# Rows normalised and routed in the leading steps, one table of tasks, the task between the pairs of scores, the product with v of the last step behind

## The chip, the cores and the metric

The kernel runs on one core of a Trainium2 chip. The metric is the device time of one execution in microseconds. The engines named are TensorE (PE in the rows, PEld its weight loads), VectorE (DVE), ScalarE (ACT), GpSimd (POOL) and SyncE (SP), whose queue issues most transfers. Each works through its own queue in order; semaphores join them.

## The reference, cut to what matters

The input x has 16 batches of 512 positions of 128 numbers. All weights are float32.

```
xn = layernorm(x)                                  # (16, 512, 128), no scale or shift
qkv = xn @ Wqkv + bqkv                             # 16 heads of 8
q, k = q*emb + rotate_half(q)*emb, k*emb + rotate_half(k)*emb    # emb: 4 sines, 4 cosines
att = softmax(q k^T / sqrt(8)) v  @ Wout + bout    # per batch and head, 512 x 512 scores
logits = silu(xn @ rw1) @ rw2                      # 16 experts
p = softmax(logits over the 512 positions); per batch and expert the 32 largest are kept,
    weights divided by their sum
y = (silu(xe @ w1) * (xe @ w2)) @ w3               # xe: the 32 chosen rows of each batch
out = x + att + (y * weight, added into its rows)
```

## The kernel before, in words

*Rows first.* For each of the 16 batches ("rows" in the code) x is loaded (`load_x`), VectorE takes mean and variance (`statistics`), GpSimd takes the power -0.5 and normalises (`layer_norm`), TensorE turns the four 128 x 128 blocks (L493), ScalarE copies the turned row to xT, TensorE multiplies with rw1 (L499), ScalarE and VectorE make the silu (L705, L805), TensorE multiplies with rw2 (L485), ScalarE halves the logits and stores them to DRAM. Normalised rows go to `xn_rows`, turned rows to `xT_dram`. The logits are then loaded again with 128 pairs of batch and expert on the partitions, twice. VectorE finds the 32 largest in four rounds of eight (`next_eight`: max, max_index, match_replace, L890 to L895), for the first half beside the last rows, for the second half behind the leading maxima.

*Attention.* q and k are projected (L514, two passes of 32-bit operands), multiplied with emb and split into three bfloat16 parts on GpSimd (`split_qk`, ten operations for a batch), stored and loaded back as stacks: 48 rows that make a score with close to 32-bit precision in one bfloat16 matmul. The stacks are held in three slots. Each score is computed twice. `score_for_max` (L536) has the queries on the partitions, and VectorE takes each row's maximum (L845). When 32 maxima of a chunk (half a batch) are there, the task "c" turns them (L526), ScalarE and VectorE split them into two bfloat16 parts (L721, `low_part` L850), and SP writes them as rows 49 and 50 of the q stack (`move_cmax`). `score_for_exp` (L549) then gives the turned score less the maximum, ScalarE takes the exp (L787) into probsT, and `times_v` (L561) multiplies with v and a column of ones: eight matmuls for four heads, added up over four steps into the one bank PV. After each group of four steps ScalarE copies PV to oT (`save_oT`, L741), SP stores it (`store_oT`), and once a batch the denominators are loaded, inverted and spread, GpSimd normalises and the task "o" multiplies with Wout.

*Steps.* There are 16 steps for a batch, 256 in all. Each step has four pairs, j = 0 to 3, of one score for the maxima of the step `LEAD` = 12 ahead and one score for the exp of this step. Scores for maxima go through three PSUM banks (SM), those for exps through three others (ST); one bank (MISC, `misc`) serves all tasks. TensorE's order in a step is: pairs 0 and 1, `times_v` of the step two back, pairs 2 and 3, the task. ScalarE and VectorE do their part of a step's task behind their first operation of the next step (`if j == 0: task(b, s - 1)`), and ScalarE copies PV behind its fourth exp of the steps 1 modulo 4. In front of step 0, 48 scores for maxima run by themselves.

*Tasks.* `TASK_AT` gives a batch's 13 tasks their steps: q and k two batches ahead (1, 2), v one ahead (3), c0 (4), the expert's xe (turned gathered rows), gate0, value0, gate1, value1 (5, 6, 7, 9, 10), o of the batch before (11), c1 (12), y0 and y1 (13, 14). Expert b is computed in batch b. A task on TensorE waits until the bank is free again (`start_task`: `misc_free`). The bank is freed by ScalarE for q, k, v, xe, o and y, and by VectorE for gate (L943, behind ScalarE's tanh L769, into `gated`), for value (L947, into `hT`) and for c (L850).

Of the kernel before, what the change touches and what calls it, by code (L numbers as in the profile page):

```python
# [35 lines left out]
PROLOGUE = ["bias", "q", "k", "v", "q1", "k1", "c", "route"]  # L36
TASK_AT = {1: "q", 2: "k", 3: "v", 4: "c0", 5: "xe", 6: "gate0", 7: "value0", 9: "gate1", 10: "value1", 11: "o",
           12: "c1", 13: "y0", 14: "y1"}
SPLIT_STEPS = 10


def has_task(b, name):

    if name in ("q", "k"):
        return b + 2 < NB
    if name in ("v", "c1"):
        return b + 1 < NB
    return name != "o" or b > 0


TASK_NO = {(None, name): n for n, name in enumerate(PROLOGUE)}
for _b in range(NB):
    for _name in TASK_AT.values():
        if has_task(_b, _name):
            TASK_NO[_b, _name] = len(TASK_NO)
LAST_TASK = len(TASK_NO)


def v_task(b):
    return TASK_NO[(None, "v") if b == 0 else (b - 1, "v")]  # L60


def qk_task(b, n):
    return TASK_NO[(None, ("q", "k")[n] + "1" * b) if b < 2 else (b - 2, "qk"[n])]

# [26 lines left out]
def attention_and_experts(nc, x, Wqkv, bqkv, Wout, bout, rw1, rw2, w1, w2, w3, table, fill, out):  # L92
# [11 lines left out]
    logits_dram = nc.dram_tensor("logits_dram", (B * E, S), F32).ap()  # L104
# [4 lines left out]
    with ExitStack() as ctx:  # L109
# [15 lines left out]
        rw2_sb = sb("rw2_sb", [P, E])  # L125
# [8 lines left out]

        xT = sb("xT", [P, 4, S])
        stats = sb("stats", [P, 2, T, 6])
        mean = sb("mean", [P, 2, T])
        apart = sb("apart", [P, 2, T])
        var_in = sb("var_in", [P, 2, T])
        pace = sb("pace", [P, 1])  # L140
        var_eps = sb("var_eps", [P, 2, T])
        minus_half = sb("minus_half", [P, T])
        rstd = sb("rstd", [P, 2, T])
        rt = sb("rt", [P, 2, S])
        rh = sb("rh", [P, 2, S])
        lg = sb("lg", [E, 2, S])
# [26 lines left out]
        xt = probsT[:, 0:4, :].rearrange("p a (t d) -> p a t d", t=T)  # L173
        xn = probsT[:, 4:8, :].rearrange("p a (t d) -> p a t d", t=T)
# [13 lines left out]
        xe = sb("xe", [P, S])  # L188
        th = sb("th", [P, S])
        gated = sb("gated", [P, S])  # L190
        hT = sb("hT", [P, NF, S])
        y_raw = sb("y_raw", [P, T, D])
        ys = sb("ys", [P, T, D])
# [3 lines left out]
        misc = psum[:, MISC, :]  # L197

        consts_in = sem("consts_in")
        weights_in = sem("weights_in")  # L200
        ones_set = sem("ones_set")
        v_ones_set = sem("v_ones_set")
        half_set = sem("half_set")
        paced = sem("paced")
        fill_in = sem("fill_in")
        wqk_made = sem("wqk_made")
        x_in = [sem(f"x_in{n}") for n in range(4)]
        ln_step = sem("ln_step")
        var_made = sem("var_made")
        rstd_made = sem("rstd_made")  # L210
        xn_made = sem("xn_made")
        xT_done = sem("xT_done")
        xT_kept = sem("xT_kept")
# [4 lines left out]
        lg_done = sem("lg_done")  # L218
        lg_made = sem("lg_made")
        xn_out = [sem(f"xn_out{n}") for n in range(4)]  # L220
        xT_out = [sem(f"xT_out{n}") for n in range(4)]
        lg_out = [sem("lg_out0"), sem("lg_out1")]
# [39 lines left out]
        def through(b, par, per=DMA):  # L262

            return (b - par) * (per // 2) + per

        def before(b, par, per=DMA):

            return (b - par) * (per // 2)

        def among_first(b, number):  # L270

            return isinstance(b, int) and b < number

        def is_row(b, number):

            return isinstance(b, int) and b == number

# [4 lines left out]
        def phase1(body, b=None):  # L282

            for u in range(4):
                body(u if b is None else b + u, u % 2, u)

        def ahead(b, u):

            return b * (DMA // 4) + (DMA - u * (DMA // 4))

        block = ctx.enter_context(nc.Block())
        N_CONSTS, N_WEIGHTS = 4, 4
# [3 lines left out]
        def _(sp):  # L296
            def load_x(b, u):

                after(sp, xn_made, b - 3)
                sp.dma_start(xt[:, u], rows[bass.ds(b * S, S), :].rearrange("(t p) d -> p t d", p=P)  # L300
                             ).then_inc(x_in[u], DMA)

            def store_row(b, par, u):


                after(sp, xn_made, b + 1)
                sp.dma_start(xn_rows[bass.ds(b * S, S), :].rearrange("(t p) d -> p t d", p=P), xn[:, u]
                             ).then_inc(xn_out[u], DMA)
                after(sp, xT_made, b + 1)
                sp.dma_start(xT_dram[bass.ds(b * P, P), :], xT[:, u]).then_inc(xT_out[u], DMA)  # L310

            load_x(0, 0)
            sp.dma_start(consts[:], table).then_inc(consts_in, DMA)
            sp.dma_start(rw1_sb[:], rw1).then_inc(consts_in, DMA)
            sp.dma_start(rw2_sb[:], rw2).then_inc(consts_in, DMA)
            sp.dma_start(bout_all[:], bout.rearrange("(a d) -> a d", a=1).broadcast_to([P, D])).then_inc(consts_in, DMA)
            load_x(1, 1)
            sp.dma_start(wqkv[:], Wqkv).then_inc(weights_in, DMA)
            sp.dma_start(bias_row[:], bqkv.rearrange("(a d) -> a d", a=1)).then_inc(weights_in, DMA)
# [3 lines left out]
            load_x(2, 2)  # L323
            load_x(3, 3)

            def store_parts(b):

                if b >= 2:
                    sp.wait_ge(stacks_in[(b - 2) % SLOTS], 4 * DMA * ((b - 2) // SLOTS + 1))
                for n in range(2):  # L330
                    sp.wait_ge(split_step, SPLIT_STEPS * b + SPLIT_STEPS - 1 + n)
# [20 lines left out]
            def first_rows(b, par, u):  # L352
                store_row(b, par, u)
                load_x(b + 4, u)

# [8 lines left out]

            set_one_rows()
            phase1(first_rows, 0)
            phase1(first_rows, 4)
            store_parts(0)
            sp.dma_start(out_rows, rows).then_inc(out_in, DMA)
            phase1(first_rows, 8)  # L370

            def load_logits(t):

                after_all(sp, lg_out, DMA * (t + 1) * B // 4)
                sp.dma_start(router[:, t], logits_dram.rearrange("(t p) s -> t p s", p=P)[t]).then_inc(lg_in[t], DMA)

            def last_rows(b, par, u):
                store_row(b, par, u)
                if u == 0:
                    load_logits(0)  # L380
                elif u == 1:
                    fill_stacks(0)

            phase1(last_rows, B - 4)
            for n, w in enumerate((w1, w2)):
                sp.dma_start(w12[:, 0, n, :], w[0]).then_inc(w_in[0], DMA)
            sp.dma_start(w3_sb[:, 0], w3[0].rearrange("(f p) d -> p f d", p=P)).then_inc(w_in[0], DMA)

            load_logits(1)

            def load_xT(b):
                sp.dma_start(xT[:, b % 4], xT_dram[b * P:(b + 1) * P, :]).then_inc(xT_in[b % 4], DMA)


            sp.wait_ge(hid_done, B)
            after_all(sp, xT_out, DMA * B // 4)
            for b in range(1, 4):
                load_xT(b)
            store_parts(1)
            fill_stacks(1)  # L400

            def move_cmax(chunk, no):

                b, half = divmod(chunk, 2)
                sp.wait_ge(misc_free, no + 1)
                for r in range(2):
                    for part in range(2):
                        row = HALF * r + SCORE_ROWS + part
                        sp.dma_start(
                            q_stack[row:row + 1, b % SLOTS, 4 * half:4 * half + 4, :].rearrange(  # L410
                                "p a (m q) -> p (a m) q", m=KB),
                            cmax[16 * r:16 * r + 16, chunk % 2, part, :]).then_inc(cmax_in[chunk % 2], DMA)
# [28 lines left out]

            move_cmax(0, TASK_NO[None, "c"])

            for b in range(B):
                par = b % 2
                if b > 0:
                    store_oT(b - 1, 1 - par, 3)
                    load_den(b - 1, 1 - par)
                if b + 1 < B:
                    if b > 0:  # L450
                        sp.wait_ge(misc_done, TASK_NO[b - 1, "y1"] + 1)
                    for n, w in enumerate((w1, w2)):
                        sp.dma_start(w12[:, 1 - par, n, :], w[b + 1]).then_inc(w_in[1 - par], DMA)
# [25 lines left out]
        def _(pe):  # L479
# [93 lines left out]
            def first_rows(b, par, u):  # L573
# [14 lines left out]
                elif b == 3:  # L588
                    project_v(3, 0)
# [523 lines left out]
```

## Time and profile before

| | |
|---|---|
| median of the runs | 952.66 us (3 runs, 952.03 to 954.25) |
| profiled execution | 954.89 us, its span 953.1 us |
| mean granted TensorE clock | 0.939 |
| busy TensorE, VectorE, ScalarE, GpSimd | 829.9, 753.3, 674.3, 460.8 us |
| first pair of scores of both kinds | 156.2 us |
| last product with v | ends at about 924.4 us |

Times in the rows are microseconds from the span's start. In a timeline row stand start, length, engine, line and operation, output and input, the count, and in brackets the idle time in front with what ended it. Equal neighbours are merged into one row; a matmul's length reaches from its issue to its modelled end, so the next one can start before it.

### The profile page before, as it was taken

How to read it: one execution, taken by the hardware profiler on the slowest of the kernel's cores; microseconds unless marked ns; L12 is line 12 of the kernel's file. 1: busy time of each engine (PE TensorE's matmuls, PEld its weight loads, DVE VectorE, ACT ScalarE, POOL GpSimd, SP SyncE). 2: the span in 40 equal slices, each digit the busy share in tenths (PEclk: the TensorE clock that was granted, in tenths of full speed). 3: DMA queues.
4: the chain of work that ended last, by engine and by line, in shares of the span. 5: the costliest groups of instructions: out<-in, count | busy, mean ns of one | idle time of the engine just before them, and what ended most of it. 6: DMA issues, size and time to landing. Idle time of an engine off the chain costs nothing.

```text
span 953.1 us, 14918 instructions
## 1 busy us (share of the span) xinstructions
PE 829.9 (87%) x5034; PEld 239.5 (25%) x5034; DVE 753.3 (79%) x1394; ACT 674.3 (71%) x1322; POOL 460.8 (48%) x443
## 2 busy tenths in 40 slices
PE   5766494999999999999999999999999999999870
PEld 2221010222223232322222322232223232323220
DVE  5435498898989898989898989898989898999400
ACT  1323103888888888888888888888888888888860
POOL 7977212436463636363636373727273637233232
PEclk9878555999999999999999999999999999999995
DMA  5598460435656565555555556565646464631222
GB/s 160 156 313 221 117 160 13 109 55 139 93 141 92 142 90 143 91 137 96 136 98 130 102 123 109 126 106 124 109 111 124 92 130 97 124 71 21 42 28 40
DMA packets 99869, 107.47 MB, mean 113 GB/s; under 512 B 18565, under 2 KB 84614, under 8 KB 96646
## 3 DMA queue, kind: packets, MB, share of 16 engines
q1 hardware_dynamic: 79570, 93.41, 40.4%
q0 software_dynamic: 19712, 12.59, 11.4%
q8 instruction: 40, 0.66, 0.3%
q10 hardware_dynamic: 512, 0.53, 0.2%
q14 instruction: 35, 0.29, 0.1%
HBM read 58.24 MB, written 51.90 MB: 116 GB/s over the span
## 4 chain that ended last, share of the span: by engine, by line
PE 59%; DVE 21%; ACT 6%; POOL 5%; issue 4%; DMA 3%; SPq 0%; POOLq 0%; ACTq 0%; DVEq 0%
PE psum L561 19%; DVE mx L845 16%; PE psum L536 14%; PE psum L549 6%; PE psum L635 6%; PE psum L514 4%; PE psum L641 4%; ACT probsT L787 4%; POOL probsT L981 3%; DVE gated L943 2%; PE psum L569 2%; PE psum L519 2%; ACT th L769 2%; DMA logits_dram<-lg 1%; POOL rstd L987 1%
## 5 line engine op out<-in xcount | busy, mean ns | idle before, releaser
L845 DVE TENSOR_REDUCE mx<-psum 128x1 f32<-128x512 f32 x1024 | 644.0, 682 | 73.0 <-PE psum L536 72.7
L787 ACT ACTIVATE probsT<-psum 128x512 f32<-128x512 f32 x1024 | 565.5, 600 | 130.0 <-PE psum L549 126.2
L536 PE MATMUL psum<-k_stack,q_stack 48*128 48x512 bf16 x1024 | 337.5, 396 | 24.3 <-DVE mx L845 20.2
L549 PE MATMUL psum<-q_stack,k_stack 50*128 50x512 bf16 x1024 | 318.8, 386 | 1.3 <-ACT probsT L787 1.2
L561 PE MATMUL psum<-probsT,v_ones 128*32 128x512 f32 x2048 | 273.6, 606 | 4.8 <-ACT oT L741 3.0
L536 PEld LDWEIGHTS psum<-k_stack,q_stack 48*128 48x128 bf16 x1024 | 70.3, 94 | 384.5 <-DVE mx L845 367.7
L1030 POOL DMA_INDIRECT out_dram<-ys,idx_all x64 | 101.4, 1584 | 19.2 <-issue 14.6
L1044 POOL TENSOR_TENSOR att_sum<-att,bout_bv 128x512 f32<-128x512 f32 x16 | 20.3, 1268 | 151.4 <-ACT att L746 151.4
L635 PE MATMUL psum<-xe,w 128*128 128x512 f32 x128 | 72.0, 645 | 5.6 <-DVE gated L943 3.4
L1018 POOL DMA_INDIRECT xg<-xn_rows,idx_all x64 | 62.5, 976 | 19.8 <-issue 19.8
L1040 POOL TENSOR_TENSOR onorm<-num,rden_all 128x512 f32<-128x512 f32 x16 | 20.3, 1271 | 106.8 <-DMA rden_all<-rden_dram 106.8
L549 PEld LDWEIGHTS psum<-q_stack,k_stack 50*128 50x128 bf16 x1024 | 66.4, 94 | 18.2 <-ACT probsT L787 15.3
L1024 POOL TENSOR_TENSOR ys<-y_raw,w_all 128x512 f32<-128x512 f32 x16 | 16.5, 1034 | 109.7 <-ACT y_raw L774 109.7
L561 PEld LDWEIGHTS psum<-probsT,v_ones 128*32 128x32 f32 x2048 | 41.7, 108 | 90.4 <-issue 84.0
L981 POOL TENSOR_SCALAR probsT<-probsT,mean,rstd 128x128 f32<-128x128 f32 x64 | 50.0, 793 | 1.7
L1003 POOL TENSOR_TENSOR full<-raw,consts 128x512 f32<-128x512 f32 x32 | 40.2, 1278 | 19.4 <-ACT raw L668 19.1
L514 PE MATMUL psum<-xT,wqk 128*128 128x512 f32 x60 | 36.6, 694 | 9.0 <-DMA xT<-xT_dram 8.3
L943 DVE SCALAR_TENSOR_TENSOR gated<-th,psum 128x512 f32<-128x512 f32 x32 | 22.0, 688 | 25.7 <-ACT th L769 25.7
L741 ACT COPY oT<-psum 128x512 f32<-128x512 f32 x64 | 38.0, 593 | 1.2 <-PE psum L561 1.2
L641 PE MATMUL psum<-w_sb,hT 128*128 128x128 f32 x256 | 37.1, 288 | 0.0
L1008 POOL TENSOR_TENSOR rest<-full,split 128x512 f32<-128x512 f32 x32 | 36.2, 1147 | 0.0
L1012 POOL TENSOR_TENSOR split<-rest,split 128x512 bf16<-128x512 f32 x32 | 36.2, 1147 | 0.0
(91 smaller groups left out, 559.3 us busy)
## 6 DMA issues: line engine op xcount, KB each, us to landing
stack_dram<-split SPq DMA_DIRECT2D x32, 384.0 KB, 3.9
q_stack<-stack_dram SPq DMA_DIRECT2D x32, 384.0 KB, 6.1
k_stack<-stack_dram SPq DMA_DIRECT2D x32, 384.0 KB, 9.2
stack_dram<-split SPq DMA_DIRECT2D x32, 256.0 KB, 4.1
o_dram<-oT SPq DMA_DIRECT2D x256, 18.0 KB
probsT<-in_L_attn_x_dram SPq DMA_DIRECT2D x16, 256.0 KB, 3.3
xn_rows<-probsT SPq DMA_DIRECT2D x16, 256.0 KB, 3.4
xT_dram<-xT SPq DMA_DIRECT2D x16, 256.0 KB, 2.2
```

Of the source, the lines that this page charges most:

```text
L514: nc.tensor.matmul(misc, wqk[:, n, :], xT_of(b), start=True, stop=True).then_inc(misc_done, 1)
L536: nc.tensor.matmul(psum[:, SM[n % 3], :], q_stack[rows, b % SLOTS, a, m * P:(m + 1) * P], k_stack[rows, b % SLOTS, a, :], start=True, stop ...
L549: nc.tensor.matmul(psum[:, ST[m % 3], :], k_stack[rows, b % SLOTS, a, i * P:(i + 1) * P], q_stack[rows, b % SLOTS, a, :], start=True, stop ...
L561: last = nc.tensor.matmul(psum[32 * j:32 * j + 32, PV, :], v_ones[:, b % 2, i, head(g, j)[2], :], probsT[:, 4 * (step % 3) + j, :], start= ...
L635: nc.tensor.matmul(misc, w12[:, par, n, f * P:(f + 1) * P], xe[:], start=True, stop=True).then_inc(misc_done, 1)
L641: last = nc.tensor.matmul(misc[:, t * P:(t + 1) * P], hT[:, f, t * P:(t + 1) * P], w3_sb[:, par, f, :], start=(f == 0), stop=(f == NF - 1))
L787: nc.scalar.activation(probsT[:, 4 * (step % 3) + j, :], psum[:, ST[m % 3], :], ACT.Exp, scale=SCALE).then_inc(exp_done, 1)
L845: nc.vector.tensor_reduce(mx[:, chunk % 2, at:at + 1], psum[:, SM[n % 3], :], AX_X, ALU.max).then_inc(max_done, 1)
L943: nc.vector.scalar_tensor_tensor(gated[:], th[:], 1.0, misc, ALU.add, ALU.mult).then_inc(misc_free, 1)
L981: last = nc.gpsimd.tensor_scalar(xn[:, u, t, :], xt[:, u, t, :], mean[:, par, t:t + 1], rstd[:, par, t:t + 1], ALU.subtract, ALU.mult)
L1018: nc.gpsimd.indirect_dma_start(xg[:, b % 2, t, :], None, xn_rows, bass.IndirectOffsetOnAxis(ap=idx_all[:, b * T + t:b * T + t + 1], axis=0 ...
L1030: nc.gpsimd.indirect_dma_start(out_rows, bass.IndirectOffsetOnAxis(ap=idx_all[:, b * T + t:b * T + t + 1], axis=0), ys[:, t, :], None, com ...
```

## The change

One table of tasks by step (`schedule`) takes the place of prologue list and `TASK_AT`. It begins at step -12, so that tasks run beside the leading maxima. Experts no longer belong to batches: their 112 tasks are spread evenly over the free steps from 24 to 247. A task that has the same engines as before keeps its operations.

```
+FFN_FROM = 24
+FFN_TO = LAST - 8
+
+
+def schedule():
+
+    at = {-9: ("q", 2), -8: ("k", 2), -6: ("v", 1)}
+    for g in range(4):
+        at[4 * g - 11] = ("l", g)
+    for b in range(1, NB):
+        if b > 2:
+            at[16 * (b - 2) + 1] = ("q", b)
+            at[16 * (b - 2) + 2] = ("k", b)
+        if b > 1:
+            at[16 * (b - 1) + 3] = ("v", b)
+        at[16 * b + 11] = ("o", b - 1)
+    for chunk in range(2 * NB):
+        at[8 * chunk - 4] = ("c", chunk)
+    at[FFN_FROM - 3] = ("route", 0)
+    experts = [(name, e) for e in range(16) for name in ("xe", "gate0", "value0", "gate1", "value1", "y0", "y1")]
+    free = [step for step in range(FFN_FROM, FFN_TO) if step not in at]
+    for n, task in enumerate(experts):
+        at[free[n * len(free) // len(experts)]] = task
+    return at
+
+
...
```

Read out, steps 112 to 127 hold: value0, q, k, v, c, none, gate1, value1, y0, none, y1, o, c, xe, gate0, none, and 128 begins with value0. In the leading steps stand the logits of four batches each ("l", steps -11, -7, -3, 1), q and k of batch 2 (-9, -8), v of batch 1 (-6) and c of chunks 0 and 1 (-4, 4). The routed lists are turned in step 21.

TensorE's loop is now this one; `hidden_row` is the product with rw1, `turn_row` the turning of one batch's normalised row:

```
+            for step in range(-LEAD, LAST):
+                for j in range(4):
+                    if step + LEAD < LAST:
+                        score_for_max(step + LEAD, j)
+                    if step >= 0:
+                        score_for_exp(step // 16, step % 16, j)
+                    elif j == 1:
+                        turn_row(step + LEAD + 4)
+                    if j == 1:
+                        task(step)
+                if step <= 0:
+                    hidden_row(step + LEAD + 3)
+                if step >= 1:
...
+                    times_v((step - 1) // 16, (step - 1) % 16 // 4, (step - 1) % 4)
```

ScalarE does its part of the task behind its third exp of the same step, and copies PV where it did:

```
+                    if j == 0 and step <= 1:
+                        router_tanh(step + LEAD + 2)
+                    if j == 2:
+                        task(step)
+                    if j == 1 and step < 0:
+                        save_xT(step + LEAD + 4)
+                        if step < -1:
+                            layer_norm(step + LEAD + 5)
+                    if j == 3 and step % 4 == 1 and step >= 4:
+                        save_oT((step - 2) // 16, (step - 2) % 16 // 4)
```

VectorE's part stays behind the first maximum of the next step, and the router's rounds come in:

```
+            for step in range(-LEAD, LAST):
+                for j in range(4):
+                    if step + LEAD < LAST:
+                        maximum(step + LEAD, j)
+                    if j == 0:
+                        task(step - 1)
+                    if j == 3 and step % 16 == 4 and step >= 16:
+                        invert_den(step // 16 - 1)
+                    if j == 1 and step <= 1:
+                        hidden(step + LEAD + 2)
+                for t in range(2):
+                    if step in TOP_AT[t][0:4]:
+                        next_eight(t, TOP_AT[t].index(step))
+                    elif step == TOP_AT[t][4]:
+                        weights(t)
...
+TOP_AT = ((-3, -1, 1, 3, 5), (7, 9, 11, 13, 15))
```

Rows. x is loaded into its own tiles `xt` (batches 0 to 3) and into probsT (4 to 15). VectorE takes the statistics of all rows before the leading steps; GpSimd makes mean, variance and power for groups of rows (`spread`, groups of 1, 3, 4, 4, 4 rows). VectorE normalises row 0, ScalarE the others (`layer_norm`, four activations of 128 x 128 with scale and bias). Batches 0 and 1 are projected into banks of their own before the leading steps and split by VectorE (`split_first`, five operations for q and five for k), stored and loaded as stacks; the first leading step waits for the stacks of batch 0. Rows 4 to 15 are turned, copied, multiplied with rw1 and stored in the leading steps -12 to -1. Logits of four batches go to one bank and from there by transfers inside SBUF to the router's tile, without DRAM. xT of batches 0 to 3 stays in place.

SP works through the steps as well: the maxima rows are moved by two transfers of larger pieces in place of four, in the step behind the c task; `store_parts` and `fill_stacks` of batch b + 2 stand in steps 8 and 9 of batch b, those of batch 2 in step -5; x is copied to the output in 16 pieces in steps 0 to 15 (before, in one transfer among the rows). GpSimd's split, gathers and adds stand behind the step of their task.

## Rows read from the trace of the kernel before

**Rows 1.** Windows by stage: length, busy PE, PEld, DVE, ACT, POOL, clock, DMA share, GB/s

```profile
0.00:25.00 25.00, 13.06 (x28) 5.88 (x28) 13.34 (x80) 4.83 (x8) 18.93 (x28) 1.00 0.54 163
...
156.00:884.00 728.00, 697.42 (x4600) 199.42 (x4598) 653.40 (x1080) 605.68 (x1189) 356.36 (x324) 0.99 0.54 107
```

**Rows 2.** Timeline of TensorE, products with v (L561), scores (L536) and a task (L635)

```profile
408.50 1.06 PE L561 MATMUL psum<-probsT,v_ones 128*32 128x512 f32 x8
...
409.49 0.39 PE L536 MATMUL psum<-k_stack,q_stack 48*128 48x512 bf16 x1
...
411.12 0.39 PE L536 MATMUL psum<-k_stack,q_stack 48*128 48x512 bf16 x1
...
411.66 1.06 PE L561 MATMUL psum<-probsT,v_ones 128*32 128x512 f32 x8
...
419.90 0.39 PE L536 MATMUL psum<-k_stack,q_stack 48*128 48x512 bf16 x1
...
420.44 1.06 PE L561 MATMUL psum<-probsT,v_ones 128*32 128x512 f32 x8
...
422.22 1.13 PE L635 MATMUL psum<-xe,w 128*128 128x512 f32 x2 [0.17 <-DVE gated L943]
...
423.81 1.07 PE L561 MATMUL psum<-probsT,v_ones 128*32 128x512 f32 x8
...
426.73 1.07 PE L561 MATMUL psum<-probsT,v_ones 128*32 128x512 f32 x8
...
459.66 1.06 PE L561 MATMUL psum<-probsT,v_ones 128*32 128x512 f32 x8
```

**Rows 3.** TensorE and ScalarE around PV's copy; last, who waited for line 741

```profile
879.10 1.06 PE L561 MATMUL psum<-probsT,v_ones 128*32 128x512 f32 x8
...
880.10 0.39 PE L536 MATMUL psum<-k_stack,q_stack 48*128 48x512 bf16 x1
...
881.59 1.06 PE L561 MATMUL psum<-probsT,v_ones 128*32 128x512 f32 x8
...
884.75 1.07 PE L561 MATMUL psum<-probsT,v_ones 128*32 128x512 f32 x8 [0.60 <-ACT oT L741]
...
880.55 2.06 ACT L787 ACTIVATE probsT<-psum 128x512 f32<-128x512 f32 x4 [0.43 <-PE psum L549]
...
884.01 0.59 ACT L741 COPY oT<-psum 128x512 f32<-128x512 f32 x1
...
  PE psum L561: 3.0, 6
```

**Rows 4.** Timeline of VectorE around a gate task

```profile
420.33 0.69 DVE L845 TENSOR_REDUCE mx<-psum 128x1 f32<-128x512 f32 x1 [0.31 <-PE psum L536]
421.48 0.69 DVE L943 SCALAR_TENSOR_TENSOR gated<-th,psum 128x512 f32<-128x512 f32 x1 [0.46 <-ACT th L769]
422.08 2.48 DVE L845 TENSOR_REDUCE mx<-psum 128x1 f32<-128x512 f32 x4
```

**Rows 5.** The page's group of the gate's product on VectorE

```profile
L943 DVE SCALAR_TENSOR_TENSOR gated<-th,psum 128x512 f32<-128x512 f32 x32 | 22.0, 688 | 25.7 <-ACT th L769 25.7
```

**Rows 6.** Half clock: window of the leading maxima; rounds of eight; products at that clock

```profile
112.00:144.00 32.00, 29.52 (x51) 5.10 (x51) 28.36 (x48) 2.04 (x7) 9.21 (x10) 0.50 0.50 119
...
147.17 0.70 DVE L890 MAX8 vals<-left 128x8 f32<-128x512 f32 x1
...
149.49 0.70 DVE L890 MAX8 vals<-left 128x8 f32<-128x512 f32 x1
...
161.52 2.07 PE L514 MATMUL psum<-xT,wqk 128*128 128x512 f32 x2
...
164.49 1.94 PE L561 MATMUL psum<-probsT,v_ones 128*32 128x512 f32 x8
```

**Rows 7.** DMA issues: size, median us from issue to landing

```profile
stack_dram<-split SPq DMA_DIRECT2D x32, 384.0 KB, 3.9
...
k_stack<-stack_dram SPq DMA_DIRECT2D x32, 384.0 KB, 9.2
```

More of the change, by code:

```diff
@@ L33 @@
 NB = 16
-PROLOGUE = ["bias", "q", "k", "v", "q1", "k1", "c", "route"]
-TASK_AT = {1: "q", 2: "k", 3: "v", 4: "c0", 5: "xe", 6: "gate0", 7: "value0", 9: "gate1", 10: "value1", 11: "o",
-           12: "c1", 13: "y0", 14: "y1"}
 SPLIT_STEPS = 10
[L42 to L55, printed above, removed]
+LAST = 16 * NB
+FFN_FROM = 24
[19 more added lines that the diff above has]
+    return at
+TASKS = schedule()
+STEP_OF = {task: step for step, task in TASKS.items()}
+TASK_NO = {("v", 0): 0}
+for _step in sorted(TASKS):
+    TASK_NO[TASKS[_step]] = len(TASK_NO)
 LAST_TASK = len(TASK_NO)
[L59 to L64, printed above, removed]
 def head(g, j):
@@ L320, in _ @@
+            for b in range(1, 4):
+                load_x(b)
             sp.dma_start(bv[:], bqkv[2 * D:3 * D].rearrange("(h d a) -> d h a", d=HD, a=1),
@@ L363, in set_one_rows, with move_cmax @@
                     ).then_inc(fill_in, DMA)
[L365 to L402, printed above, removed]
-                b, half = divmod(chunk, 2)
[L405 to L412, printed above, removed]
+            def move_cmax(chunk):
+                b, half = divmod(chunk, 2)
+                sp.wait_ge(misc_free, TASK_NO["c", chunk] + 1)
+                for part in range(2):
+                    sp.dma_start(
+                        q_stack[SCORE_ROWS + part::HALF, b % SLOTS, 4 * half:4 * half + 4, :],
+                        cmax[:, chunk % 2, part, :]).then_inc(cmax_in[chunk % 2], DMA)
             def store_oT(b, par, g):
@@ L605, in _ @@
-            start_task(TASK_NO[None, "route"])
-            for n in range(4):
-                last = nc.tensor.transpose(misc[0:CAP, n * P:(n + 1) * P], route_in[:, n, :], ident)
-            last.then_inc(misc_done, 1)
-            def task(b, s):
-                par = b % 2
-                name = TASK_AT.get(s)
-                if (b, name) not in TASK_NO:
+            pe.wait_ge(wqk_made, 2)
+            for n in range(2):
+                last = nc.tensor.matmul(psum[:, BIAS, n:n + 1], bqk_row[0:1, n, :], one[0:1, 0:1], start=True, stop=True)
@@ new lines, in _ @@
+            last.then_inc(bias_done, 1)
+            pe.wait_ge(consts_in, DMA)
+            turn_row(0)
+            first_qk(0)
+            turn_row(1)
+            first_qk(1)
+            project_v(TASK_NO["v", 0], 0)
+            pe.wait_ge(weights_in, DMA * N_WEIGHTS)
+            pe.wait_ge(wqk_made, 3)
+            nc.tensor.matmul(psum[:, BIAS, P:P + D], bv_wide[:], wo[:], start=True, stop=True).then_inc(bias_done, 1)
+            turn_row(2)
+            hidden_row(0)
+            turn_row(3)
@@ new lines, in hidden, with statistics @@
+                if b >= 4:
+                    dve.wait_ge(misc_done, TASK_NO["l", b // 4 - 1] + 1)
+                nc.vector.scalar_tensor_tensor(rh[:, b % 4], rt[:, b % 2], 1.0, psum[:, HIDDEN[b % 2], :], ALU.add,
+                                               ALU.mult).then_inc(rh_made, 1)
+            def statistics(first, end):
+                for b in range(first, end):
+                    dve.wait_ge(x_in[b], DMA)
+                    for t in range(T):
+                        last = nc.vector.bn_stats(stats[:, b, t, :], x_of_row(b)[:, t, :])
+                    last.then_inc(stats_made, 1)
@@ L996, in split_qk @@
+            def split_qk(b):
+                for at in range(SPLIT_STEPS):
                     k, n = divmod(at, 2)
@@ L1057, in _ @@
[L1057 to L1073 removed]
+                sums[0] += 1
```

766 lines of the change are left out of this document (387 added, 379 removed).

## The prediction

> **What bounds the kernel now.** I read the windows by stage first. Of the span of 953.1 us 156 lie before the first pair of scores, 728 are steps with both kinds of score [rows 1], 41 steps without maxima and 28 lie behind. In the large stage TensorE is busy 697 of 728 us at full clock, VectorE 653, ScalarE 606: TensorE is next to full, VectorE close behind. In the stretch up to 156 us none is full, and the clock is half in its last third [rows 6].
>
> Then the timeline of TensorE, where the period is to be seen: the product with v (eight matmuls, called V here) starts at 411.66 and, 16 steps later, at 459.66 [rows 2]: 48.0 us, 3.0 a step. A step without a task lasts 2.49 us (879.10 to 881.59, [rows 3]), one with a task of four-pass matmuls 3.16 (408.50 to 411.66, [rows 2]), others 3.13 or 3.14. Its parts are V 0.99 (to 409.49), two pairs and the task 1.63 (to 411.12), two pairs 0.54 (to 411.66): TensorE without a gap. The value step is 3.37 (420.44 to 423.81) [rows 2].
>
> **The order inside a step.** Before: pair, pair, V, pair, pair, task. After: pair, pair, task, pair, pair, V. TensorE's work is the same; what matters is who hands what back, and when. TensorE runs its matmuls in order, so a wait at V or at a task holds all later scores.
>
> *V waits for the bank.* PV is one bank. The first V of each group of four steps waits until ScalarE has copied the last group out (L559, L741), and ScalarE still does that at step 1 modulo 4, behind its fourth exp. Before, the group's last V stood in the middle of that step and the next in the middle of the following one: four pairs and a task between, so the wait cost 3.0 us in 6 places in all [rows 3]. After, the group's last V ends a step 0 modulo 4 and the next V ends step 1 modulo 4, behind the fourth pair whose exp the copy has to follow. Its length, from V's last end: the exp starts 0.45 us after its pair (880.10 to 880.55), each next 0.487 later (four in 2.06 less one of 0.60, over three), the copy, at 884.01, takes 0.59 and V starts 0.15 behind it, at 884.75 [rows 3]. Empty step: 0.45 + 4 x 0.487 + 0.59 + 0.15 = 3.14 us until V, against 1.49 now (880.10 to 881.59): +1.65. Step with a task: the third pair starts at 1.62 (409.49 to 411.12), so 1.62 + 0.45 + 0.49 + 0.49 (the task's ScalarE operation, as long as an exp) + 0.49 + 0.59 + 0.15 = 4.28 against 2.17: +2.1. With the task on VectorE alone (value) +1.62. Read from the new table, steps 24 to 243 have 55 such places: 12 q, 15 gate or xe, 9 value, 8 y, 11 empty: 35 x 2.1 + 9 x 1.62 + 11 x 1.65 = 106 us. Nothing hides it: while V waits no pair is issued, and the three banks of either kind hold only work that is done by then.
>
> *The task waits for VectorE.* gated and hT free the task bank. VectorE does them, as before, behind the first maximum of the next step. Before, the next task was at that step's end, two pairs and V later: 0.17 us of idle at 422.22 [rows 2]. After, it follows the second pair. The maximum starts 0.43 after its pair (419.90 to 420.33), the operation 0.60 later (as 421.48 to 422.08), the next task 0.74 behind its start (421.48 to 422.22) [rows 2, 4]: 1.77 against 0.54 at which TensorE is ready, +1.22. What goes is VectorE's wait for the tanh, 25.7 us in 32 places [rows 5]; but it lies within value steps of 3.37 that return only 0.2 each, and the new wait is six times that. In steps 24 to 243, 49 gates and values have a task right behind them (experts are 8 of 16 steps, no longer kept apart): 49 x 1.22 = 60 us. 12 have an empty step behind, with a fifth operation for VectorE in it: 2.92 as now (423.81 to 426.73, [rows 2]) for 2.49, 0.43 each, 5 us. A c step is held by the maxima; its low_part then comes behind a maximum that is late by 0.4: 1.35 against 0.54, +0.8 where a task follows, 20 times: 16 us.
>
> **The loop, summed.** Steps 24 to 243: 161 tasks x 3.15 + 59 others x 2.49 = 654; with 106 + 60 + 5 + 16 it is 841 us, 3.8 a step. Before, the same steps are 220 x 3.0 = 660.
> Steps 0 to 23: 5 x 3.15 + 19 x 2.49 = 63; V's wait three times 1.65 and twice 2.1, 9; one c wait, 0.8; two rows of the router, 2. The rounds of eight, now inside, are 2.32 us each of VectorE (147.17 to 149.49) [rows 6]: four lie where it is full, 9.3; two lie behind steps in which V waits and show 0.65 each; weights and routed list 2.5. Sum 88.
> Steps 244 to 255: 9 x 2.4 + 3 x 2.85 + 5.5 of V's waits = 36. Together 965 us, against 768 (156.2 to 924.4).
>
> **The lead-in.** What goes: rows paced by GpSimd's normalisation; the round trips of logits and xT; maxima alone at half clock, and 12 us of top-8 with TensorE idle [rows 6]. What comes: the first stacks need rows and weights in, some 1.5 MB at 163 GB/s [rows 1], 11 us; mean and power 3, norm, turn, copy and q, k about 5; then ten operations of split_first at some 0.65 on VectorE behind the statistics of rows 4 and 5: until 23.5. Parts 3.9 and stacks up to 9.2 us to landing [rows 7], with issue: first pair at 36. Then twelve steps. TensorE per step at full clock: four scores 0.9, turn 0.6, task 1.08, hidden 1.06 = 3.6; VectorE 4 x 0.6 + 0.6 = 3.0. SP stands behind store_parts(2) in step -5, and the copy of x to the output leaves this stretch. I take 4.7 a step, since the first ones run at half clock, four scores in 1.7, twice their time at full clock, and 2.07 for each of the other products [rows 6]: 56, step 0 at 92. Bounds: 12 x 3.6 behind 30 is 73; 12 x 7.1 behind 36 is 121.
>
> **Behind the last V**: copy, den, rden, onorm, product, output: 28.7 us (924.4 to 953.1), unchanged; only the expert's add is gone from it.
>
> Sum: 92 + 965 + 28.7 = 1086 us of span, against 953.1. The profiled execution took 954.89, 1.8 above its span; the median of the runs is 952.66, 0.2% under it. So 1086 + 1.8 - 2.2 = 1085.
>
> GpSimd and SP: per 16 steps GpSimd has two splits' ten operations, four gathers, four adds and two sums, some 26 of now 61 us; none of its new places in the step order is short. SP passes c at its step and may stand at step 8 for the split; the maxima row is due three steps after c. I cost both at nothing; were SP late by the whole of a store, 3.9 us for each of 14 rows, +55.
>
> **Rivals.**
> 1. *One of the two waits is not there.* Without V's waits (120) the time is 965, without the task's (81) 1004. Against: both follow from the order in each queue.
> 2. *Both are taken up, and it gets faster.* If the engines drift so that ScalarE's copy and VectorE's operation are done when TensorE arrives, 1085 - 120 - 81 = 884. It decides from the point where ScalarE has a full step of distance. For: now neither wait shows. Against: st has three banks, so a fourth exp can't be ahead of its own pair. Break-even needs 132 of the 201 us hidden.
> 3. *The clock falls.* With 1.2 to 2.1 us of gaps TensorE is busy some 3.0 of 3.8 us. Rows show the half clock in 112 to 144 us with TensorE paced by the maxima, and 0.99 over the full stage [rows 1], where the gaps are all below 1 us. At half clock a task step is 1.7 + 1.94 + 2.07 = 5.7 (164.49 and 161.52, [rows 6]), 2.5 more: one step in eight at half clock costs 30 x 2.2, about 66: 1150; all, some 1550.
> The Trainium skill, "TensorE: Matmul & The Clock Gate", section "HAM oscillation — how this bites in real kernels", says that waits recurring between bursts of matmuls can return the array to its half clock each time. By that rule this change would pay again in the loop, rival 3; by the rows alone I leave the clock full.
> 4. *No change*: lead-in and loop cancel; needs a loop of 832.
>
> **How the numbers follow.** Forecast 0.76, one wait missing 0.07, both 0.07, clock 0.08, cancel 0.02. Within the forecast: lead-in -19 to +29, each V wait +-0.3 (+-19), each task wait +-0.3 (+-15), SP up to +55, so 1045 to 1130. The range takes in the run without the task's wait, 1004, and one in eight steps at half clock: 1003 to 1150. 0.2% (1.9 us) is about what a measurement can tell from no change. Faster 0.08 (rival 2 and half of 4), same 0.01, slower 0.91.
>
> **What would show it.** V idle 1.6 to 2.2 us on ScalarE's oT copy in some 63 places; L635 and other tasks idle 1.2 us on gated or hT in some 50; gated without its wait for th; TensorE's busy share in the loop down from 96% to below 80%; per 16 steps some 61 us; step 0 near 92 us at L549's first matmul. I am wrong if the first V of a group starts right behind its fourth pair, or if the lead-in is beyond 120 us, or the clock row shows less than 1.0 in the loop.

## The result and the profile after

The changed kernel takes 1219.82 us in the median of 4 runs (1212.92 to 1234.36), the kernel before 952.35: a ratio of 1.278, 95% interval 1.271 to 1.285. One of the four executions, 1234.36 us, counts as slow, being over 1.5% above the fastest; it is left out of the ratio and of the comparisons below, where the changed kernel stands at 1217.0. The profiled execution took 1212.92 us, its span is 1211.1. The forecast was 1085 with a range to 1150: the direction is right, the size is not, 135 us are missing.

The page of the changed kernel, three groups of TensorE and VectorE's maxima (line, engine, operation, tiles, count, then busy time and mean, then idle time in front and its releaser), and the clock by slices of 30 us, in tenths:

```profile
L871 DVE TENSOR_REDUCE mx<-psum 128x1 f32<-128x512 f32 x1024 | 657.6, 684 | 345.8 <-PE psum L537 344.5
...
L566 PE MATMUL psum<-probsT,v_ones 128*32 128x512 f32 x2048 | 317.7, 696 | 115.0 <-ACT oT L739 115.0
...
L631 PE MATMUL psum<-xn,w 128*128 128x512 f32 x128 | 84.8, 749 | 38.2 <-DVE xn L937 19.5
...
L637 PE MATMUL psum<-w_sb,xt 128*128 128x128 f32 x256 | 41.8, 313 | 15.0 <-DVE xt L941 10.4
...
PEclk8587878788899988899898889998887789798875
```

VectorE now waits 346 us for scores; before it was 73. TensorE's products with v wait 115.0 us for ScalarE's copy of PV, where 3.0 were shown in [rows 3]. Gate, value and y tasks (L631, L637) wait for VectorE's operations. And the clock, full in every slice of the steps before, now goes up and down to the end.

Windows of the changed kernel, as in [rows 1]: up to the first pair of step 0, and steps 24 to 243, whose edges are the products with v of steps 22 and 242, which stand at the ends of steps 23 and 243:

```profile
0.00:116.00 116.00, 59.80 (x203) 23.29 (x205) 69.10 (x171) 46.10 (x101) 34.20 (x67) 0.75 0.76 192
...
215.00:1138.00 923.00, 732.41 (x4243) 196.97 (x4245) 607.11 (x984) 556.62 (x1091) 337.50 (x300) 0.88 0.40 81
```

Step 0 begins at 116 us, not at 156. Steps 24 to 243 last 923 us (923.2 from V to V) at a mean clock of 0.88; from the same V to the same V it was 658 before, at 1.00 (window of TensorE alone, kernel before):

```profile
232.00:890.00 658.00, 630.14 (x4197) 1.00 0.55 110
```

The two waits are to be seen one by one. TensorE's timeline of the changed kernel:

```profile
501.53 2.08 PE L637 MATMUL psum<-w_sb,xt 128*128 128x128 f32 x8 [1.16 <-DVE xt L941]
...
504.51 1.94 PE L566 MATMUL psum<-probsT,v_ones 128*32 128x512 f32 x8
...
511.66 1.06 PE L566 MATMUL psum<-probsT,v_ones 128*32 128x512 f32 x8
...
515.80 1.07 PE L566 MATMUL psum<-probsT,v_ones 128*32 128x512 f32 x8 [1.58 <-ACT oT L739]
...
527.62 1.10 PE L513 MATMUL psum<-xT,wqk 128*128 128x512 f32 x2 [1.25 <-DVE xn L937]
...
531.38 1.70 PE L566 MATMUL psum<-probsT,v_ones 128*32 128x512 f32 x8 [2.13 <-ACT oT L739]
```

511.66 to 515.80 is an empty step 1 modulo 4: V starts 3.14 us after the last V's end (its next pair is at 512.66), 1.58 of it idle. 531.38 is one with a task: 2.13 idle. The q task at 527.62 waits 1.25 for a gate's product on VectorE (the profile calls gated xn and hT xt, since the expert's tiles lie in those of the rows). Rows 501.53 and 504.51 show the third thing: a y task of 2.08 and a V of 1.94 us, nearly twice the 1.06 to 1.16 of full clock, behind a wait at V of 1.56 us (until 498.77) and the task's own of 1.16.

What ScalarE did at 515: four exps, then the copy, and V starts behind it.

```profile
513.11 2.07 ACT L783 ACTIVATE probsT<-psum 128x512 f32<-128x512 f32 x4 [0.31 <-PE psum L554]
...
515.04 0.62 ACT L739 COPY oT<-psum 128x512 f32<-128x512 f32 x1
```

And VectorE at 526: the maximum, and only then the operation that frees the task bank (the task starts at 527.62).

```profile
526.18 0.69 DVE L871 TENSOR_REDUCE mx<-psum 128x1 f32<-128x512 f32 x1 [0.25 <-PE psum L537]
...
526.79 0.68 DVE L937 SCALAR_TENSOR_TENSOR xn<-xn,psum 128x512 f32<-128x512 f32 x1
```

### The profile page after: what moved, and what is told of

Same layout as the page of the kernel before. It is cut to its first block, busy times and chain, and to the rows that moved or that the text cites. A ratio compares the mean times of both kernels' runs of the same rounds, so it can differ in the third digit from the quotient of the medians.

```text
span 1211.1 us, 14744 instructions
## 1 busy us (share of the span) xinstructions
PE 904.9 (75%) x5034; PEld 246.9 (20%) x5034; DVE 755.6 (62%) x1307; ACT 689.8 (57%) x1365; POOL 398.1 (33%) x389
## 4 chain that ended last, share of the span: by engine, by line
PE 61%; DVE 17%; ACT 11%; issue 4%; DMA 4%; SPq 1%; POOL 1%; ACTq 0%; POOLq 0%; DVEq 0%
PE psum L566 22%; PE psum L537 14%; DVE mx L871 12%; PE psum L631 7%; PE psum L554 5%; ACT probsT L783 5%; PE psum L637 3%; PE psum L513 3%; ACT oT L739 3%; PE psum L574 2%; DVE xt L941 2%; PE psum L518 1%; DVE xn L937 1%; PE psum L488 1%; DMA probsT<-in_L_attn_x_dram 1%
## 5 line engine op out<-in xcount | busy, mean ns | idle before, releaser
L566 PE MATMUL psum<-probsT,v_ones 128*32 128x512 f32 x2048 | 317.7, 696 | 115.0 <-ACT oT L739 115.0
L537 PE MATMUL psum<-k_stack,q_stack 48*128 48x512 bf16 x1024 | 352.8, 425 | 40.8 <-DVE mx L871 39.1
L554 PE MATMUL psum<-q_stack,k_stack 50*128 50x512 bf16 x1024 | 350.3, 426 | 5.1 <-ACT probsT L783 2.7
L631 PE MATMUL psum<-xn,w 128*128 128x512 f32 x128 | 84.8, 749 | 38.2 <-DVE xn L937 19.5
L1064 POOL DMA_INDIRECT out_dram<-xt,idx_all x64 | 101.4, 1584 | 19.4 <-issue 14.6
L1058 POOL TENSOR_TENSOR xt<-xt,w_all 128x512 f32<-128x512 f32 x16 | 16.6, 1035 | 159.6 <-ACT xt L773 156.2
L637 PE MATMUL psum<-w_sb,xt 128*128 128x128 f32 x256 | 41.8, 313 | 15.0 <-DVE xt L941 10.4
L637 PEld LDWEIGHTS psum<-w_sb,xt 128*128 128x128 f32 x256 | 35.3, 214 | 30.7 <-DVE xt L941 15.1
L574 PE MATMUL psum<-wo,onorm 128*128 128x128 f32 x128 | 21.2, 317 | 23.5 <-POOL onorm L1072 14.1
L631 PEld LDWEIGHTS psum<-xn,w 128*128 128x128 f32 x128 | 22.1, 216 | 72.7 <-DVE xn L937 30.9
```

Source lines behind the costliest of these rows:

```text
L537: nc.tensor.matmul(psum[:, SM[n % 3], :], q_stack[rows, b % SLOTS, a, m * P:(m + 1) * P], k_stack[rows, b % SLOTS, a, :], start=True, stop ...
L554: nc.tensor.matmul(psum[:, ST[m % 3], :], k_stack[rows, b % SLOTS, a, i * P:(i + 1) * P], q_stack[rows, b % SLOTS, a, :], start=True, stop ...
L566: last = nc.tensor.matmul(psum[32 * j:32 * j + 32, PV, :], v_ones[:, b % 2, i, head(g, j)[2], :], probsT[:, 4 * (step % 3) + j, :], start= ...
L574: last = nc.tensor.matmul(misc[:, t * P:(t + 1) * P], onorm[:, t * P:(t + 1) * P], wo[:], start=True, stop=True)
L631: nc.tensor.matmul(misc, w12[:, b % 2, n, f * P:(f + 1) * P], xe, start=True, stop=True).then_inc(misc_done, 1)
L637: last = nc.tensor.matmul(misc[:, t * P:(t + 1) * P], hT[:, f, t * P:(t + 1) * P], w3_sb[:, b % 2, f, :], start=(f == 0), stop=(f == NF - 1))
```

## The experiments

Each was timed beside the kernel before on the same chip; that kernel's median was 951.7 to 952.7 us on the chips used. "Loop" is the time between these two V in the profiled execution, 220 steps, and the sums of TensorE's waits in it are from the same execution's timeline.

| kernel | median us | ratio (95%) | loop us | V's waits | waits for the task bank | clock in the loop |
|---|---|---|---|---|---|---|
| before | 952 | 1 | 658 | 1 | 2 | 1.00 |
| changed | 1217.0 | 1.278 (1.271 to 1.285) | 923 | 102 | 74 | 0.88 |
| copy early | 1002.6 | 1.052 (1.051 to 1.054) | 738 | 0 | 76 | 1.00 |
| bank freed early | 1126.0 | 1.180 (1.175 to 1.185) | 849 | 100 | 7 | 0.89 |
| both | 939.2 | 0.985 (0.983 to 0.988) | 677 | 0 | 12 | 0.99 |
| waits at V filled | 1130.4 | 1.192 (1.186 to 1.198) | 845 | filled, 9 left | 76 | 1.00 |
| copy behind third exp | 1124.0 | 1.182 (1.177 to 1.186) | 846 | 75 | 75 | 0.95 |
| before, new order in a step | 1229.1 | 1.290 (1.284 to 1.296) | 899 | 110 | 71 | 0.91 |
| changed, old order in a step | 939.1 | 0.987 (0.985 to 0.990) | 673 | 5 | 4 | 1.00 |

**Copy of PV behind the first exp.**

```diff
-                    if j == 3 and step % 4 == 1 and step >= 4:
+                    if j == 0 and step % 4 == 1 and step >= 4:
                         save_oT((step - 2) // 16, (step - 2) % 16 // 4)
```

> The changed kernel, with ScalarE's copy of PV behind the first exp of steps 1 modulo 4 in place of the fourth. Theory (wait at V, plus a clock that falls because TensorE stands still): the 63 waits at V, 115 us in the profile of the changed kernel, go; the clock of the loop (0.88) rises in part with them, so about 1040 to 1070, mean clock above 0.89. Rival (the clock falls for another reason, or the wait is only put off to the task): 1105 or more with a clock as low as before.

It took 1002.61 us, 214 less than the changed kernel and 37 below the 1040 to 1070; the waits at V had been 115. Window of the loop and one task behind a gate:

```profile
205.00:943.00 738.00, 644.72 (x4247) 183.66 (x4243) 605.53 (x984) 554.11 (x1091) 336.51 (x299) 1.00 0.49 101
...
505.57 1.13 PE L631 MATMUL psum<-xn,w 128*128 128x512 f32 x2 [1.16 <-DVE xn L937]
```

The clock of the loop is 1.00, though the waits for the bank are all there, 1.16 us at 505.57. So nearly half of what came back was no wait but the clock, more of it than I had expected ("in part"), and these waits alone do not take the clock down here. The loop went from 923.2 to 738.2, by 185.0; V's waits in it were 101.5 of that, which leaves 83.5. This is what the clock gave back as far as the subtraction can tell; the filled waits below show it.

**Bank freed in the task's own step.**

```diff
-                    if j == 0:
-                        task(step - 1)
+                    if j == 3:
+                        task(step)
```
(in VectorE's loop)

> The changed kernel, with VectorE's part of a task behind the fourth maximum of the task's own step in place of the first maximum of the next step. Theory: the waits of tasks for VectorE (about 78 us of L631, L637, L513, L574, L624) shrink to some 0.2 each, the waits at V stay at 63 and 115 us: about 1120 to 1150. Rival (the clock hangs on the waits for the task bank, which come at TensorE's side of the step in a row): also the clock goes above 0.92 and the time to 1080 or less.

1126.03 us, as the theory had it: 91 less. The page's row for V and the window of the loop:

```profile
L566 PE MATMUL psum<-probsT,v_ones 128*32 128x512 f32 x2048 | 312.2, 685 | 113.7 <-ACT oT L739 113.7
...
211.00:1059.00 848.00, 722.42 (x4241) 194.99 (x4235) 601.95 (x983) 556.75 (x1091) 336.29 (x298) 0.89 0.43 88
```

V's waits are nearly unchanged at 113.7 and so is the clock, 0.89: the waits at V bring it down without those for the bank, and the rival falls. The loop is 74.3 us shorter, for 67 fewer of waits.

**Both edits.**

> Both edits together. Theory: neither wait is left, the loop is back at 48 to 49 us for 16 steps and the clock in it at 0.97 or more; with step 0 at 116 us and steps 0 to 23 at some 80: 905 to 930, faster than the kernel before. Rival (the new table itself is slow, or the clock stays low): 1000 or more, clock in the loop below 0.92.

939.23 us: 1.5% below the kernel before (0.983 to 0.988), which is less than the 2% from which a difference is called faster here, and 9 us beyond the 905 to 930. Window of the loop, TensorE alone:

```profile
202.00:879.00 677.00, 642.84 (x4244) 0.99 0.53 110
```

The loop is 677 us, 48.0 to 49.3 for 16 steps but for the first 16, which take 55.9 with one wait of 4.7 us for gathered rows in them. 12 us of waits for the bank are left in 49 places, 0.2 to 0.3 each. Against the old loop 20 us are missing; a version further down, with the same table and TensorE's same order, wins 18 of them back.

**The kernel before with the new order inside a step alone.**

```diff
                         score_for_exp(b, s, j)
-                        if j == 1 and step >= 2:
-                            times_v((step - 2) // 16, (step - 2) % 16 // 4, (step - 2) % 4)
-                    task(b, s)
-            times_v(B - 1, 3, 2)
+                        if j == 1:
+                            task(b, s)
+                    if step >= 1:
+                        times_v((step - 1) // 16, (step - 1) % 16 // 4, (step - 1) % 4)
...
-                        if j == 0:
-                            task(b, s - 1)
+                        if j == 2:
+                            task(b, s)
```
(first TensorE, below ScalarE)

> The kernel before, with nothing but the order inside a step: the task behind the second pair, the product with v of the last step behind the fourth, ScalarE's part of the task behind its third exp; VectorE's part and the copy of PV stay. Theory (the order alone costs the time): 63 waits at V of 1.6 to 2.1 us and 80 waits for the bank, some 190 us, and the clock falls as in the changed kernel: 1190 to 1250, clock of the loop near 0.88. Rival (the lead-in and the table carry the loss): below 1100.

1229.07 us. The page's row for V and the window of the loop (before, this row had 4.8 us of idle time):

```profile
L561 PE MATMUL psum<-probsT,v_ones 128*32 128x512 f32 x2048 | 294.8, 648 | 126.3 <-ACT oT L741 126.2
...
252.00:1152.00 900.00, 702.27 (x4203) 188.87 (x4203) 600.91 (x976) 551.13 (x1082) 318.63 (x283) 0.91 0.40 79
```

63 waits at V, as forecast; in the loop 68 waits for the bank, 71 us, and a clock of 0.91 where about 0.88 was expected. The order by itself makes the loss, 277 us; lead-in, routing and table only took 12 off it.

**The changed kernel with the old order.** V of the step two back behind the second pair, the task at the step's end, ScalarE's part behind the first exp of the next step; the rest as changed.

> The changed kernel with the old order inside a step: V of the step two back behind the second pair, the task at the step's end, ScalarE's part of it behind the first exp of the next step. Lead-in, table, routing and rows stay as changed. Theory (lead-in worth 40 us, the order the whole loss): 930 to 955, clock of the loop 0.97 or more. Rival (the packed table needs other places than the old order): above 980.

939.13 us, a ratio of 0.987. The rest of the change is worth 13 us by itself, less than 2%. Window of the loop, TensorE alone:

```profile
203.00:876.00 673.00, 641.98 (x4241) 1.00 0.54 110
```

**The waits filled.** This separates the clock from the wait: TensorE is held just as long, but is not idle.

```diff
+            def fill_wait(step):
+
+                t = step + LEAD + 1
+                b, r, a, m, _ = score_tile(t, 0)
+                pe.wait_ge(max_done, 4 * t - 2)
+                rows = slice(HALF * r, HALF * r + SCORE_ROWS)
+                for _ in range(8 if step in TASKS else 5):
+                    nc.tensor.matmul(psum[:, SM[4 * t % 3], :], q_stack[rows, b % SLOTS, a, m * P:(m + 1) * P],
+                                     k_stack[rows, b % SLOTS, a, :], start=True, stop=True)
...
+                    if step % 4 == 1 and step >= 5 and step + LEAD + 1 < LAST:
+                        fill_wait(step)
                     times_v((step - 1) // 16, (step - 1) % 16 // 4, (step - 1) % 4)
```

> The changed kernel with the wait at V kept, but filled: ahead of V in the steps 1 modulo 4 TensorE repeats the next step's first score for a maximum, eight times where the step has a task and five times where it has none (some 0.22 us each at full clock, 1.1 to 1.7 us in a wait of 1.6 to 2.1), into the bank that this score will overwrite. Nothing is signalled by the repeats. Theory (the changed kernel loses some 115 us to the waits at V themselves and some 80 to 100 more to the clock that falls with TensorE standing still): the waits are as long for all other engines, the clock of the loop is back at 0.97 or more, and the time is 1105 to 1145, although TensorE does more. Rival (what the early copy gave back beyond the waits was not the clock but the looser coupling of the engines): 1200 or more.

1130.36 us, 87 less with some 400 matmuls more. Window of the loop, a wait for the bank, the filling (L648) and V:

```profile
211.00:1056.00 845.00, 736.38 (x4650) 220.74 (x4652) 606.12 (x985) 556.17 (x1091) 337.59 (x300) 1.00 0.43 88
...
527.67 1.16 PE L637 MATMUL psum<-w_sb,xt 128*128 128x128 f32 x8 [1.16 <-DVE xt L953]
...
529.21 1.89 PE L648 MATMUL psum<-k_stack,q_stack 48*128 48x512 bf16 x8
...
531.20 1.07 PE L566 MATMUL psum<-probsT,v_ones 128*32 128x512 f32 x8
```

The filling ends as ScalarE's copy frees V, which starts at 531.20. In 46 of the 63 places V starts 0.14 us behind the copy's end, as in all 63 of the changed kernel, in the others up to 1.2 behind it, 4.6 us in all: the waits are hardly longer and hardly shorter. The waits for the bank stand there as before (1.16). The clock is 1.00, and the loop 844.9 us against 923.2. So the falling clock, and not the length of the waits, cost 78 us in the loop, and 82.5 of the whole span (1128.6 against 1211.1). Rival "looser coupling" falls.

**The copy behind the third exp.** `j == 3` becomes `j == 2` in the condition of `save_oT`.

> The changed kernel with the copy of PV behind the third exp and the task's operation of steps 1 modulo 4: each wait at V is shorter by one exp, 0.49 us, so 1.1 to 1.6 us, 63 places, 31 us less in all. If the clock stays as in the changed kernel: 1185 to 1195. If it goes back to full with waits of this length: 1090 to 1120. Theory has no number for which; the clock of the loop will say.

1124.03 us, between the two numbers:

```profile
L566 PE MATMUL psum<-probsT,v_ones 128*32 128x512 f32 x2048 | 295.0, 650 | 84.2 <-ACT oT L739 84.2
...
209.00:1055.00 846.00, 680.43 (x4249) 189.22 (x4251) 606.16 (x985) 557.42 (x1092) 337.34 (x299) 0.95 0.43 88
```

Waits of 84.2 us in place of 115.0, and a clock of 0.95 in place of 0.88: 93 us gone for 31 of waits. In the three kernels that differ only in the copy's place the clock follows in degrees: 0.88, 0.95, 1.00.

**A version that beats both.** The copy of PV behind the first exp, ScalarE's part of a task behind the second exp, VectorE's behind the third maximum; in the lead-in hidden(0) and hidden(1) ahead of statistics(8, 12), statistics(12, 16) in step -8, stacks of batch 2 moved in step 1.

> Copy of PV behind the first exp, ScalarE's part of a task behind the second exp and VectorE's behind the third maximum of the same step; in the lead-in the product of rows 0 and 1 of the router ahead of the statistics of rows 8 to 11, those of rows 12 to 15 in step -8, and the stacks of batch 2 moved in step 1. Theory: 12 us of waits for the task bank and 16 to 25 us of the lead-in go from the 939 us of both edits alone: 900 to 925, faster than both kernels. Rival (the lead-in is held by transfers, whatever stands behind them): 925 to 940.

917.02 us, 0.964 of the kernel before (0.961 to 0.967). Window of the loop and, from the lead-in, ScalarE's normalisation:

```profile
195.00:854.00 659.00, 640.95 (x4243) 182.27 (x4243) 598.54 (x984) 556.85 (x1091) 336.17 (x298) 0.99 0.55 113
...
61.84 1.65 ACT L697 ACTIVATE xn<-probsT,shift,rstd 128x128 f32<-128x128 f32 x4 [10.40 <-issue]
```

No wait for the bank is left, 16 steps take 47 to 48 us (the first 16 of the loop 53.5), the loop 659.4. The lead-in gained only 6 us (step 0 at 110), where 16 to 25 were expected: ScalarE stands 10.4 us before it can normalise again. By the program it waits there until the row whose buffer it writes has been stored; that store landed at 61.77. SP's queue at that time, issuing the loads of rows 12 to 15 and the next stores:

```profile
48.03 3.71 SPq L286 DMA_DIRECT2D probsT<-in_L_attn_x_dram  x4
...
51.78 6.55 SPq L292 DMA_DIRECT2D xn_rows<-xn  x2
```

Four loads take 3.7 us to issue and two stores 6.6; both come after the fills.

**Rows 8 to 15 loaded ahead.** SP issues the loads behind those of rows 4 to 7.

> The best version so far (917 us), with the loads of x for rows 8 to 15 (2 MB) issued by SP right behind those of rows 4 to 7, ahead of all stores of parts and fills of stacks. Theory (the lead-in, 116 us where 92 were forecast, is long because SP issues these loads only behind the fills, 47 us, and statistics and normalisation wait for them 10 to 16 us): step 0 some 5 to 10 us earlier although the first stacks come up to 11 us later: 905 to 915. Rival (the bytes are the limit, in whatever order): 915 to 925, the wait only moves to the first stacks.

910.04 us (0.956, 0.953 to 0.958). The exp scores (count, then first and last start) begin at 105 us:

```profile
L550 PE MATMUL psum<-q_stack,k_stack x1024: 376/386/631, 105.1 to 879.2; 50*128 50x512 bf16 x171
```

So the place of the loads in the queue is worth 5 us of the lead-in, the lower end of what the theory had, and the first leading score comes 1 us later (39.5), not 11.

**The same loads issued by ScalarE's queue.**

> The same loads issued by ScalarE's queue after the copy of row 1 (some 17 us), so that they run beside SP's stores. Theory: SP's queue is free of the 3.5 us of issue twice and of standing behind the fills; step 0 10 to 15 us earlier: 900 to 910. Rival (bytes): 915 to 925.

913.23 us (0.959, 0.957 to 0.962), step 0 at 108.5: 3 us worse than from SP's queue. Neither 900 to 910 nor the rival's 915 to 925 was met; whose queue issues them is not what holds the lead-in. ScalarE's normalisation still keeps TensorE waiting, 15.6 us in ten places with the loads first; what sets this was not tried.

## Why the prediction was wrong, by its own steps

**The wait at V: right.** Forecast 1.62 to 2.1 us each, 106 in the loop, 63 places and 120 in all. Measured 1.28 to 2.13 (1.56 or 1.58 in most empty and value steps, 1.83 with a y task, 2.05 or 2.13 with the other tasks), 101.5 in the loop, 63 places, 115.0 in all. The row behind it was [rows 3].

**The wait for the task bank: right.** Forecast 1.22 each in 49 places behind gate and value, 60 us, and 0.8 in 20 behind c, 16 us; measured 0.94 to 1.25 in 49 places, 55.6 us, and 0.75 to 1.14 in 20, 18.5 us. With both waits gone in full, in the version of 917 us, the loop is 659.4, where the forecast's sum without them is 654 + 5.

**The loop at full clock: right in size.** Forecast 841. The kernel whose waits are filled, which has the same waits and a clock of 1.00, takes 844.9, 4.6 of the whole being fillings that outlast the wait; the one without V's waits takes 738.2, where 841 - 106 = 735.

**The clock: this step failed.** Rival 3 said what happens and got 0.08; the forecast kept the clock full, on the ground that the full stage of [rows 1] stood at 0.99. But that stage had no gap of this length, so it could not speak for one. [Rows 6] had TensorE at half clock in a window that the maxima paced; that was a warning, though with TensorE busy 29.52 of 32.00 us there the row has no gap to compare either. The prediction had named a clock row below 1.0 in the loop as a sign of being wrong. Measured 0.88 in the loop and 78 us by the filled kernel. The price per step at half clock was about right, its share too small: 215 of the 923 us were at half clock, 23%, where rival 3 priced one step in eight, 66 us. At its 5.7 us a step these 215 us are 38 steps, at 2.2 each 83 us. (By the same price all steps at half clock would come to 1085 + 8 x 66 = 1613, not to 1550.) By the rule of the Trainium skill ("TensorE: Matmul & The Clock Gate", section "HAM oscillation — how this bites in real kernels") that waits recurring between bursts can return the array to its half clock each time, the trace agrees: 0.88 in the loop, with 29 of its 220 V at over 1.8 us. In the page's own case the waits are for transfers and some 3 to 5 us long; here 1.3 to 2.1 us did it.

**The lead-in: mis-sized by 24 us.** Step 0 at 116 against 92, inside its bounds of 73 to 121. The first leading score comes at 44 (forecast 36), and these are TensorE's waits from 36 us to step 0 (us in total, times, longest):

```profile
PE psum L537 <- DVE mx L871: 18.1, 2, 15.9
...
PE psum L476 <- ACT xn L697: 6.8, 1, 6.8
...
PE psum L488 <- DVE rh L815: 6.5, 1, 6.5
```

The last of them stands just ahead of the first score, at 42.27: VectorE had the router's product of row 0 behind the statistics of rows 8 to 11, and waited 6.88 us for those rows. That is where most of the first 8 us went; with this product moved ahead, in the version of 917 us, the first score starts at 38.4. The wait of 15.9 us, listed first, is VectorE standing in front of rows 12 to 15, whose loads SP issues at 47 us behind the second fill:

```profile
38.04 3.50 DVE L823 BATCH_NORM_STATS2 stats<-probsT 128x6 f32<-128x128 f32 x16 [6.88 <-DMA probsT<-in_L_attn_x_dram]
...
58.20 3.45 DVE L823 BATCH_NORM_STATS2 stats<-probsT 128x6 f32<-128x128 f32 x16 [15.48 <-DMA probsT<-in_L_attn_x_dram]
```

The 6.8 us come from ScalarE's copy, which waited for a transfer of the turned rows, while the stacks of batch 2 move:

```profile
110.20 0.58 ACT L681 COPY xT_row<-psum 128x512 f32<-128x512 f32 x1 [9.80 <-DMA xT_dram<-xT_row]
```

I had put the first scores behind the transfers of stacks but no wait for rows still to come, neither ahead of the twelve steps nor in them. (The 1.5 MB at 163 GB/s would be 9.2 us, not the 11 of the forecast.) Steps 0 to 23 took 99 us against 88 and steps 244 to 255 some 46 against 36; both have the low clock in them:

```profile
116.00:215.00 99.00, 73.36 (x398) 14.73 (x397) 76.18 (x148) 57.17 (x115) 11.24 (x12) 0.78 0.22 65
...
1138.00:1184.00 46.00, 37.20 (x190) 10.16 (x189) 2.69 (x6) 28.76 (x57) 11.32 (x8) 0.78 0.17 24
```

Without V's waits, in the kernel with the early copy, they take 88 and 33 us, where the forecast less these waits is 79 and 30.5. Together: 24 + 11 + 82 + 10 - 2 (behind the last V) = 125 us of span. The other 10 us are the median of the runs, which is 7 above the profiled execution here and 2 below it before; runs of the kernels whose clock falls spread by 0.7 to 1.8%, those of the others by 0.2 to 0.6%, and of the filled one by 0.9%.

**SP and GpSimd at nothing: held in the loop.** TensorE waits there once for either, 4.8 us for gathered rows. In the lead-in it did not hold: the waits above for rows and for the transfer of a turned row are waits for what SP issues.

**Rivals.** One wait missing, both taken up, no change: none came. Where an edit took one wait out, the time was above the rival's price, 1002.6 against 965 without V's waits and 1126.0 against 1004 without the task's, the second with the clock still at 0.89. What "both taken up" would be worth was forecast as 884; with both edits it was 939, 55 above, 24 of it the lead-in.

## What to carry to other kernels

When an order puts the consumer of a bank directly behind the producer's last step, look at where the engine that empties the bank does so in its own queue: one `j == 3` against `j == 0` was worth 214 us here. Add up the gaps that a new order opens on TensorE and, where they recur through the whole loop and are longer than any the old trace shows, price the lower clock as part of the forecast and not as a rival. Work moved into a lead-in also needs its loads early in the queue: step 0 came 40 us earlier, and 11 more once order and loads were mended.

## What the runs showed of the hardware

TensorE's clock has two levels, 1.2 and 2.4 GHz, and a mean of 0.88 is a mix of both. The clock fell 40 times in the changed kernel's loop, 39 of them in a wait at V or within 2.2 us behind its end (waits of 1.3 to 2.1 us), the fortieth in a single wait of 4.8 us for gathered rows. With nearly all waits for the bank gone and those at V left it was 0.89. With the waits for the bank alone, 69 of 0.7 to 1.25 us in the loop, it was 1.00; with waits at V of 0.8 to 1.65 it was 0.95. Whether the length of a wait or how often waits come counts for more, these runs do not separate. That repeats of a score, whose results nobody uses, made a kernel 87 us faster by filling these waits was new to me: the same places, 0.88 to 1.00.
